# Six-layer perceiver kernel: ScalarE's weight sums at another place in latent attention, four weight loads one step earlier

## The edit

ScalarE's two sums of a group move from the middle of a step (after its first pair of exponentials, ahead of the turned probabilities) to the end of the step before. The sums of the first group move ahead of the second token tile's copies, and those of the second group from step 0 to before it. The loads of groups 11 to 14 move from steps 2 to 5 to steps 1 to 4 of SyncE's program. The steps of the means and of the rounding (`D_MEANS`, `D_ROUNDS`) stay.

```diff
-    D_MEANS, D_LOADS, D_ROUNDS = {0: 9, 1: 10, 4: 11, 5: 12, 6: 13, 7: 14}, {2: 11, 3: 12, 4: 13, 5: 14}, {0: 8, 1: 9, 2: 10, 4: 11, 5: 12, 6: 13, 7: 14}
+    D_MEANS, D_LOADS, D_ROUNDS = {0: 9, 1: 10, 4: 11, 5: 12, 6: 13, 7: 14}, {1: 11, 2: 12, 3: 13, 4: 14}, {0: 8, 1: 9, 2: 10, 4: 11, 5: 12, 6: 13, 7: 14}
...
                         output_out(b - 2, (s - 2) % 8, tile - (1 if s % BT < 2 else 0))
-                    if u == 0 and b + 1 in D_MEANS:
-                        sum_group(act, D_MEANS[b + 1])
                     if not (b == 0):
                         turn_out(b - 1, u, first)
                 scale(b, j, 0)
+                if b + 2 in D_MEANS:
+                    sum_group(act, D_MEANS[b + 2])
 
             input_out(0, 0)
             latent_out(0)
             act.wait_ge(seg_link.sem, 2)
             distances(0, 0, True)
+            sum_group(act, D_MEANS[0])
             for t in range(1, NT):
                 input_out(t, t % 2)
                 latent_out(t)
-            sum_group(act, D_MEANS[0])
+            sum_group(act, D_MEANS[1])
             steps(step)
```

## What the kernel has to compute

```python
x = x + adapter_attention(layernorm(x), mask, ctx, ...)      # layer 0
x = x + self_attention(layernorm(x), ...)
x = x + ternary_ffn(layernorm(x), w1, g1, w2, g2, w3, g3)
x = x + latent_attention(layernorm(x), ctx, seg_id, ...)     # layer 1
x = x + gated_attention(layernorm(x), ...)
x = x + experts(layernorm(x), router_w, gate_w, up_w, down_w)

# latent attention
kv_c, q_c = kv @ W_kvc, q @ W_dq
scores = (q_nope . k_nope + rope(q_rope) . rope(k_rope)) / sqrt(128 + 64)
good   = (k_ids <= seg_id) & (k_ids >= seg_id - 8)
out    = softmax(where(good, scores, -1e30)) @ v @ W_o

# each expert weight matrix (8 experts x gate, up, down), once
s  = 1 / max(mean(abs(w)), 1e-5)
wq = clip(round(w * s), -1, 1) / s
```

## The kernel as it stood

| what | value |
|---|---|
| time, median of 2 runs | 368.05 us (366.76 to 369.35) |
| profiled execution: time | 367.71 us |
| profiled execution: span of the slowest core | 365.9 us (others from 361.6) |
| busy over the span: PE, DVE, ACT, POOL | 78%, 67%, 58%, 25% |
| chain that ended last, by engine | PE 38%, DVE 30%, ACT 15%, issue 10% |
| all weight sums on ScalarE (L250) | 30 of 1,051 ns mean, 31.3 us |
| of these in latent attention | 12 |
| latent attention, first exponential to last output copy | 195.55 to 267.03 us |

### Profiler output for the unedited kernel

How to read it: one execution, slowest core, us unless ns; L and a number is a source line. 1 busy time by engine, 2 the same in 40 slices (tenths; PEclk the granted TensorE clock), 3 DMA queues, 4 the chain that set the end, 5 groups by cost and what they waited for, 6 DMA issues and landing times.

```text
span 365.9 us, 6263 instructions; the slowest of 8 cores (361.6 to 365.9 us)
## 1 busy us (share of the span) xinstructions
PE 287.0 (78%) x2083; PEld 205.2 (56%) x2083; DVE 246.2 (67%) x668; ACT 211.7 (58%) x531; POOL 91.3 (25%) x142
## 2 busy tenths in 40 slices
PE   1898999999967867988765987997679867748754
PEld 0886767667745644836454865675457644324333
DVE  2246688887895365749478997656313993496983
ACT  2128776588761154366235577888724851578981
POOL 1011122211111010121044465222005650532110
PEclk9999999999999995599896699899878888898998
DMA  6997015432042895330051055440000000000000
GB/s 171 276 304 165 25 30 148 117 116 71 5 140 91 254 274 203 116 115 3 8 157 31 1 141 153 139 145 1 2 0 3 13 15 4 0 3 0 0 14 17
DMA packets 21283, 31.74 MB, mean 87 GB/s; under 512 B 13506, under 2 KB 14980, under 8 KB 19204
## 3 DMA queue, kind: packets, MB, share of 16 engines
q1 hardware_dynamic: 21252, 31.35, 30.3%
HBM read 30.52 MB, written 0.26 MB: 84 GB/s over the span
## 4 chain that ended last, share of the span: by engine, by line
PE 38%; DVE 30%; ACT 15%; issue 10%; POOL 3%; DMA 2%; SPq 0%; DVEq 0%; ACTq 0%; POOLq 0%
PE ps L782 3%; PE ps L2881 3%; ACT a_pr L518 2%; PE ps L2027 2%; DMA a_rope<-in_a_rope 2%; ACT g_abs L250 2%; PE ps L813 2%; DVE d_qs L1848 2%; PE ps L868 2%; PE ps L832 2%; DVE a_nm L637 2%; ACT d_pr L1787 2%; ACT d_pr L1767 2%; PE ps L798 2%; PE ps L1511 1%
## 5 line engine op out<-in xcount | busy, mean ns | idle before, releaser
L518 ACT ACTIVATE a_pr<-ps,a_nm 128x257 f32<-128x257 f32 x64 | 29.9, 478 | 13.9 <-DVE a_nm L637 13.9
L250 ACT ACTIVATE g_abs<-g_ring 128x1024 bf16<-128x1024 f32 x30 | 31.3, 1051 | 0.0
L1787 ACT ACTIVATE d_pr<-d_st,d_nm 128x257 f32<-128x257 f32 x32 | 16.0, 502 | 15.4 <-DVE d_nm L1882 15.4
L2881 PE MATMUL ps<-f_wt,f_nxT 128*128 128x512 bf16 x64 | 18.9, 433 | 6.8 <-DVE f_act L2771 4.6
L2005 PE MATMUL ps<-d_kc,d_qc 128*128 128x257 f32 x64 | 20.3, 445 | 3.2 <-POOL d_qc L1698 3.1
L637 DVE TENSOR_REDUCE a_nm<-ps 128x2 f32<-128x514 f32 x32 | 21.9, 683 | 0.0
L157 POOL TENSOR_TENSOR rstd_all<-std_all,neg_half 128x2 f32<-128x2 f32 x6 | 4.3, 713 | 69.4 <-DVE std_all L150 69.4
L453 POOL TENSOR_TENSOR a_sf<-a_sf,a_ratio 128x256 f32<-128x256 f32 x8 | 4.9, 615 | 63.1 <-DVE a_ratio L666 63.1
L832 PE MATMUL ps<-ident,a_pr 128*128 128x128 f32 x128 | 19.8, 278 | 0.6 <-DVE a_pT L645 0.6
L645 DVE COPY a_pT<-ps 128x512 f32<-128x512 f32 x24 | 16.4, 686 | 5.0 <-PE ps L832 5.0
L289 DVE TENSOR_SCALAR g_int<-g_ring,f_ws 128x1024 int16<-128x1024 f32 x24 | 18.2, 776 | 0.0
(11 more groups left out here) (363 smaller groups left out, 802.3 us busy)
## 6 DMA issues: line engine op xcount, KB each, us to landing
g_ring<-in_g_w SPq DMA_DIRECT2D x15, 1024.0 KB, 6.4
a_cT<-in_ctx SPq DMA_DIRECT2D x8, 257.0 KB, 3.0
d_cT<-in_ctx SPq DMA_DIRECT2D x8, 257.0 KB, 5.4
d_wo<-in_d_wo SPq DMA_DIRECT2D x1, 2048.0 KB, 10.6
a_wqk<-in_a_wqk SPq DMA_DIRECT2D x2, 512.0 KB, 7.4
d_wuq<-in_d_wuq SPq DMA_DIRECT2D x1, 768.0 KB, 4.6
b_wqk<-in_b_wqk SPq DMA_DIRECT2D x1, 512.0 KB
c_g<-in_c_g SPq DMA_DIRECT2D x1, 512.0 KB, 17.3
```

Of the source, the lines that this page charges most:

```text
L250: act.activation(g_abs[:, k, :], g_ring[:, g % SLOTS, k, :], ACT.Abs, accum_out=g_asum[:, 2 * g + k:2 * g + k + 1]).then_inc(g_abs_sum.sem, 1)
L518: ins = act.activation(pr[j][:, g, :], ps[:, S_BANK[u % 2] + k, S:LK], ACT.Exp, bias=nm[j][:, g:g + 1], accum_out=ssum[j][:, 0, g:g + 1])
L1787: ins = act.activation(pr[j][:, g, :], st[u][:, k, :], ACT.Exp, bias=nm[u][:, k:k + 1], scale=-1.0, accum_out=sm[j][:, g:g + 1])
L2881: ins = pe.matmul(ps[:, 2 + 2 * k + w, :], lhsT=nxT[s][:, c, :], rhs=wt[:, 3 * e + w, c * IE:c * IE + IE], start=(c == 0), stop=(c == KT - 1))
```

## Measured

The kernel now needs 1.2% more time.

| what | before | after |
|---|---|---|
| time, median | 368.07 us (10 runs) | 373.0 us (11 runs, 371.4 to 374.89) |
| ratio after to before | | 1.0122, 95% interval 1.0091 to 1.0153 |
| profiled execution: time | 367.71 us | 374.6 us |
| profiled execution: spans of the cores | 361.6 to 365.9 us | 362.3 to 372.7 us |
| chain that ended last: PE, DVE, ACT, DMA | 38%, 30%, 15%, 2% | 40%, 27%, 14%, 4% |

The kernel became slower by about 4.5 us (0.0122 of 368.07). Medians are of all runs, while ratios leave out those in which the cores of one die were over 1% longer at a lower granted clock, or whose time was over 1.5% above the kernel's fastest. The slowest core was core 3 before and is core 5 after; core 5 enters latent attention about 2.4 us later on the clock of its span (first exponential at 197.94 in place of 195.55), so durations are compared, not clock times.

What follows compares the result with a forecast made beforehand. No single engine but a chain through all of them was taken to bound latent attention's eight steps; about +4 us from the held-back context against -1 outside it gave 371.0 us, range 366.5 to 374.0.

Steps and rivals of the forecast that it cites:

- the stall: In latent attention, TensorE would wait 3.9 us for the context of batch 6, issued behind group 14's 1 MB load.
- the sign: Whole kernel: slower, at 371.0 us; chances 0.03 faster by over 2%, 0.80 within 2%, 0.17 slower by over 2%.
- the split of the sums: Gains by step of latent attention: about 0.6 us in step 3, 0.5 each in 4 and 6, hardly any in 5.
- the size: Whole kernel: about +4 us against -1 outside it, giving 371.0 us.
- The rival: Context of batch 6 shares the DMA engines, lands in 2.8 us, wait nearly vanishes: 366.5 us; no chance of its own.
- The absorption: In latent attention, up to 0.5 us of the output projection's own wait would absorb part of TensorE's wait for the context.
- The moved sums: ScalarE's two sums per group, moved into 2.11 us of idle at the end of a step, would take 1.5 us off.
- the 0.4 of the forecast: The moved sums of group 14 may delay the start of step 6 in latent attention by 0.4 us.
- its last sum: The closing total over latent attention: about +4 us, against -1 us outside it.

## Afterwards

### Why the prediction was right on the stall and on the sign, and wrong on the split of the sums and on the size

**The main cause.** The changed kernel took 373.0 us against 368.07, a ratio of 1.0122 (1.0091 to 1.0153), because one weight load of 1 MB, that of group 14, was put ahead of the context of batch 6 in SyncE's queue. It waits there for the ring slot of group 11, until VectorE ends that group's integers in step 4; only then do the load and the context go out, and the context lands behind the load. TensorE stood idle for it 3.00 to 4.57 us on the eight cores, and step 5 grew from 10.63 to 14.77 us in the mean. With that one load put back, the kernel took 369.27 us, 1.0007 of the kernel before run beside it (0.9967 to 1.0048). With the four loads moved and the sums left where they were it took 375.8 us (ratio 1.0167).

**The stall: right, in part by two misses that cancel.** The prediction put it at 3.9 us, from an issue right behind VectorE's integers and a landing 6.2 us later. On the slowest core the context was issued at 238.07, 0.41 us after the integers' end, landed after 5.27 us, and TensorE waited 3.39; the mean of the cores is 3.67. The prediction moved the integers forward by the 0.5 us gained until then, but not the time at which TensorE wants the context. So it left 2.3 us between the issue and that time, where the eight cores show 1.92 to 2.00. And from issue to use 4.99 to 6.57 us passed, 5.65 in the mean, not 6.2. That the two sums agree so well (6.2 less 2.3 and 5.65 less 1.98) is luck; the mechanism is not. The rival, that the context lands in its unobstructed 2.8 us and the stall nearly vanishes, needs the way to be free: in the run that kept SyncE's wait but issued the load behind the context, the context was there after 2.66 to 3.01 us, the stall was 0.30 to 0.70 us, and the kernel took 366.51 us. Both halves are needed, late issue and load ahead.

The Trainium skill, DMA: Bandwidth & Descriptors, section "Anatomy of one DMA — SWDGE (gpsimd) path", states that DMA engines wait on no semaphores and that any such wait happens on the issuing sequencer before dispatch. The trace agrees: the wait of group 14's load stands on SyncE's queue, which issues nothing from 229.83 to 237.69, and everything behind the load in program order waits with it. The same page, section "Queues, rings and completion order", has each DMA engine consume the descriptors of a ring in order; the context's 5.31 us from issue to use behind the load, on core 5, against 2.78 us without it agree with that.

**The absorption: wrong; in the mean nothing was absorbed.** The prediction let up to 0.5 us of the stall disappear in the projection's own wait. That wait did disappear, but what followed ran slower. After 4.47 us of idle on core 6 the same four key products took 2.08 us in place of 1.14, as the windows of that core show (stretch, length, busy time and instructions of TensorE, its weight loads, VectorE, ScalarE and GpSimd, then TensorE's granted clock, DMA share, GB/s):

```profile
229.00:235.90 6.90, 6.14 (x48) 4.61 (x46) 6.01 (x25) 6.12 (x19) 2.42 (x3) 1.00 0.08 11
240.40:245.00 4.60, 4.55 (x13) 3.71 (x14) 2.12 (x8) 0.00 (x0) 0.86 (x3) 0.50 0.23 61
245.00:250.00 5.00, 5.00 (x23) 3.84 (x22) 1.26 (x4) 1.58 (x5) 1.19 (x1) 0.91 0.06 0
```

The granted clock is 1.00 ahead of the stall and 0.50 behind it, the lower of the two levels (1.2 and 2.4 GHz). Step 5 lasted 16.33 us there and 13.96 on core 0, whose wait was 3.10. All eight cores were at 0.50 behind the stall, but cores 6 and 3, which had waited longest, for 2 to 3 us longer than the other six. Against the 10.94 us of step 5 with the sums moved alone, step 5 grew by 0.1 to 0.3 us less than the wait on six cores, but by 0.9 and 1.2 more on cores 6 and 3.

**The moved sums: near in total, wrong in the split.** Predicted were 0.6 us off step 3, 0.5 each off steps 4 and 6, nothing for step 5, 1.5 us in all, and 0.4 back where the sums of group 14 hold up the start of step 6. With the sums moved alone, steps 3 to 6 took 33.97 us against 35.25, 1.28 less, close to the net 1.1 by luck, as the parts are others.

Step 3 gained nothing that the sums explain: the score that opens the next step started 6.06 us after the step's first exponential before (227.93 less 221.87) and 6.05 after (230.29 less 224.24). It also waits for GpSimd's query sum behind VectorE's query work, as these rows of the kernel before, core 3, show:

```profile
227.93 1.17 PE L2005 MATMUL ps<-d_kc,d_qc 128*128 128x257 f32 x4
...
226.56 1.27 POOL L1698 TENSOR_TENSOR d_qc<-d_qc,d_qs 128x512 f32<-128x512 f32 x1 [0.28 <-DVE d_qs L1848]
```

GpSimd ends at 227.83 before and at 230.19 after, each time 0.10 us ahead of the score; 1.88 us of TensorE's wait for the sums had merely hidden that wait. Step 3 lasts about 8.0 us at the full clock with the sums in either place.

Step 4 went from 7.91 to 7.55 where the clock stayed up. The time from the first exponential of step 5 to that of step 6 grew by 0.32, as group 14's sums, 2.08 us, stand in 1.66 us of idle there; this is the 0.4 of the forecast. Step 6 gained 1.47 us, three times what was forecast: 7.94 to 6.47, as the product for its group's mean no longer waits for sums (2.18 us before, 0.76 for GpSimd's key sum now).

**The size: too small.** About 3 us were forecast (371.0), about 4.5 measured. The forecast's terms (3.9 less 0.5, plus 0.4, less 1.6 for steps 3, 4 and 6) make 2.2 us; its last sum left step 6 out and rounded, to 4 less 1. Three things were missing. The 0.5 us of absorption did not come. The sum was worked out for one core, but the time is that of the slowest of eight. Over the executions that count in the ratios, the mean span of the eight cores grew from 364.1 us (16 executions of the kernel before, beside the experiments) to 367.0 (11 of the kernel after), 2.9 us, but that of the slowest core from 366.8 to 371.0, 4.2 us; in the profiled one step 5 took 13.87 to 16.75 us, core by core, where it had taken 10.63 or 10.64. And the layers behind latent attention took 99.31 us in the mean in place of 97.42, in one profiled execution of each. That time goes with the clock that TensorE was granted over it: in the six profiled kernels 95.8 to 96.4 us on the cores at 0.91, and 100.0 to 101.5 on those at 0.84 or less. Whether the change lowers that clock is not settled: the kernel with group 14 put back has no stall, was granted 0.82 to 0.91 there, and took 96.4 to 101.5 us, core by core.

### What to carry to other kernels

An earlier place in an issuing queue is not an earlier transfer: look up what frees the load's slot, and when. If that comes after the queue's next transfer is wanted, the wait blocks the queue, and the released load then also travels ahead of the transfer that was urgent; put the small urgent transfer first (366.51 us with the load behind the context, 373.0 with it ahead). The length of the wait does not say what it costs: another load waited 15.5 us in the same queue, and TensorE waited for no context behind it. A wait that one engine shows (1.88 us for the sums) is worth nothing until the next wait behind it is known, here GpSimd's, which ended 0.10 us ahead of the same product with the sums in either place.

### What the runs showed of the hardware that was not expected

A context of 257 KB was used 2.66 to 3.01 us after its issue on the eight cores with nothing ahead of it, and 4.99 to 6.57 us after with a 1 MB load issued 0.4 us before it; TensorE was waiting for it each time. The chain of core 6 of the changed kernel shows one of the longer ones:

```profile
233.61 0.33 SPq L241
233.94 0.04 issue
233.99 6.42 DMA d_cT<-in_ctx
240.41 0.04 issue
240.45 2.08 PE ps L1952 x4
```

Behind a stall of 3.0 to 4.6 us the granted clock was 0.50 on all eight cores, and on five of them the four key products took 2.08 us in place of 1.14. Only the two longest stalls, 4.47 and 4.57 us, cost more than their own length, against step 5 with the sums moved alone. The clock fell without such a stall too: in the kernel before, core 3 was at 0.50 from 230 to 232, after a wait of 1.88 us for the sums, and the same products of batch 5 took 2.08 us there.

The time behind latent attention varied by 5 us between the cores of one execution with the same instructions (96.4 us at a granted clock of 0.91, 101.5 at 0.82, in the kernel with group 14 put back). That is more than the 4.14 us by which step 5 grew here, in a kernel whose time is that of the slowest core.
